# Attention and feed-forward on one core: the causal mask added to the row maxima, two scalings on ScalarE, and new orders of the engines

### What is the reference?

```python
q, k, v = layernorm(x), ctx, ctx
ig, fg = gates(concat(q, k, v))                       # per token and head
log_f_cum = cumsum(log_sigmoid(fg))
log_D = where(lower_triangle, log_f_cum[t] - log_f_cum[s] + ig[s], -inf)
D = exp(log_D - max(log_D))
C = (q @ k.T / 8) * D
h = (C / (max(|sum(C)|, exp(-max_log_D)) + 1e-6)) @ v
x = x + head_norm(h) * norm_w
z = fp4(layernorm(x))
x = x + fp4(silu(z @ fp4(w_gate).T) * (z @ fp4(w_up).T)) @ fp4(w_down).T
```

### What does the change do?

`hidden` is a constant of 64 columns, 0 on and below the diagonal and 3.0e38 above it. GpSimd adds it to the row maxima `mb` before ScalarE forms `exp(bias - mb)`, so that `D` comes out with zeros above the diagonal; the two selects on `D` go. The scaling of the old state and that of the values (`vk`) move, in the turns, from GpSimd to ScalarE, eight activations each with a scale per partition. The orders of operations of SyncE, ScalarE, GpSimd and VectorE within a turn are new (TensorE's stays), with loads of the context one turn earlier; the lists of the start and the end follow. `pool_St_old` and `pool_vk` still serve the start. The lists of the start and the end are left out here.

```diff
--- before.py
+++ after.py
         pick = sb("pick", [P, 2, 3 * GR])
-        mhalf = sb("mhalf", [P, NH])
+        mhalf = sb("mhalf", [P, NH]); hidden = sb("hidden", [P, S2])
...
@@ -459,35 +459,33 @@
         def sp_turn(e, u):
             tn = Tile(u + 1)
             t0 = Tile(u)
-            t1 = Tile(u - 1)
             t2 = Tile(u - 2)
             t5 = Tile(u - 5)
             t6 = Tile(u - 6)
             t8 = Tile(u - 8)
             t9 = Tile(u - 9)
             t11 = Tile(u - 11)
+            if t0.live(NT):
+                sp_xh_out(e, t0)
             if t8.live(NT):
                 sp_xqT(e, t8)
+            if tn.live(NT):
+                sp_x_in(e, tn)
             if t6.live(NT):
                 sp_wb_in(e, t6)
-            if t1.live(NT):
-                sp_c_in(e, t1)
             if t0.live(NT):
-                sp_xh_out(e, t0)
-            if tn.live(NT):
-                sp_x_in(e, tn)
+                sp_c_in(e, t0)
+                sp_xz_in(e, t0)
             if t2.live(NT):
                 sp_rows_out(e, t2)
-            if t0.live(NT):
-                sp_xz_in(e, t0)
+            if t5.live(NT):
+                sp_mb_in(e, t5)
+            if t9.live(NT):
+                sp_hqT(e, t9, 0)
             if t11.live(NT):
                 sp_stored(e, t11)
             if t9.live(NT):
-                sp_hqT(e, t9, 0)
                 sp_hqT(e, t9, 1)
-            if t5.live(NT):
-                sp_mb_in(e, t5)
-            if t9.live(NT):
                 sp_hqT(e, t9, 2)

...
         def act_D(e, t):
-            e.wait_ge(S_["mb_in"], t.of(32, 31))
+            e.wait_ge(S_["mask"], t.done())
...

+        def act_St_old(e, t):
+            e.wait_ge(S_["wb_in"], t.of(32, 31))
+            e.wait_ge(S_["u"], t.done())
+            for b in range(2):
+                for c in range(HC):
+                    i = e.activation(St[t.p][:, b, c, :], St[t.p][:, b, c, :], ACT.Identity, scale=wb[:, b, c, S2 - 1:S2])
+            i.then_inc(S_["St_old"], 1)
+
+        def act_vk(e, t):
+            e.wait_ge(S_["vc"], t.done())
+            e.wait_ge(S_["cols"], t.quads())
+            if t.has(1):
+                e.wait_ge(S_["st_mm"], t.done(1))
+            for h in range(NH):
+                i = e.activation(vk[:, 2 * (h % HC) + h // HC, :], vc[t.parity][:, 2 * (h % HC) + h // HC, :], ACT.Identity, scale=col(3, t)[:, h:h + 1])
+            i.then_inc(S_["vk"], 1)
+
...
             t9 = Tile(u - 9)
-            if t0.live(NT):
-                act_xh(e, t0)
-            if t6.live(NT):
-                cn_load(e, t6)
-            if t9.live(NT):
-                act_hz(e, t9, 1)
+            if t9.live(NT):
+                act_hz(e, t9, 2)
+            if t7.live(NT):
+                act_nm2(e, t7)
+            if t9.live(NT):
+                act_hz(e, t9, 0)
             if t2.live(NT):
                 act_warp(e, t2)
             if t7.live(NT):
-                act_nm2(e, t7)
+                act_sq2(e, t7)
+            if t9.live(NT):
+                act_hz(e, t9, 1)
+            if t7.live(NT):
+                act_x1c(e, t7)
+                act_var2(e, t7)
+            if tn.live(NT):
+                act_ln1_sum(e, tn)
             if t2.live(NT):
                 act_cols(e, t2)
-            if t9.live(NT):
-                act_hz(e, t9, 0)
-            if t7.live(NT):
-                act_sq2(e, t7)
-                act_x1c(e, t7)
-                act_var2(e, t7)
             if t8.live(NT):
                 act_silu(e, t8, 0)
-            if t9.live(NT):
-                act_h_hi(e, t9, 0)
-            if t1.live(NT) and t1.slot % 4 == 3:
-                e.preload_act_table_set(EXP_LN)
-            if tn.live(NT):
-                act_ln1_sum(e, tn)
-            if t9.live(NT):
-                act_hz(e, t9, 2)
-                act_h_hi(e, t9, 1)
             if t6.live(NT):
                 x1_load(e, t6)
+            if tn.live(NT):
+                act_ln1_mean(e, tn)
+            if t9.live(NT):
+                act_h_hi(e, t9, 0)
+            if t6.live(NT):
+                act_vk(e, t6)
+            if t8.live(NT):
+                act_silu(e, t8, 1)
             if t1.live(NT):
                 act_gpart(e, t1)
+            if t9.live(NT):
+                act_h_hi(e, t9, 1)
             if t7.live(NT):
                 act_xz(e, t7)
+            if tn.live(NT):
+                act_ln1_sq(e, tn)
             if t1.live(NT):
                 act_f_abs(e, t1)
                 act_f_neg(e, t1)
                 act_mean(e, t1)
+            if t9.live(NT):
+                act_h_hi(e, t9, 2)
+            if t1.live(NT) and t1.slot % 4 == 3:
+                e.preload_act_table_set(EXP_LN)
+            if t1.live(NT):
                 act_f_exp(e, t1)
+                act_ig(e, t1)
+            if tn.live(NT):
+                act_ln1_var(e, tn)
+            if t1.live(NT):
                 act_f_log(e, t1)
-            if t9.live(NT):
-                act_h_hi(e, t9, 2)
-            if t1.live(NT):
-                act_ig(e, t1)
             if t8.live(NT):
-                act_silu(e, t8, 1)
+                act_silu(e, t8, 2)
             if t6.live(NT):
+                act_uc(e, t6, 0)
                 act_uc(e, t6, 1)
-                act_uc(e, t6, 0)
+                act_sq(e, t6)
             if tn.live(NT):
-                act_ln1_mean(e, tn)
-            if t6.live(NT):
-                act_sq(e, t6)
+                act_xh(e, tn)
             if t7.live(NT):
                 act_x_hi(e, t7)
-            if t8.live(NT):
-                act_silu(e, t8, 2)
-            if tn.live(NT):
-                act_ln1_sq(e, tn)
-                act_ln1_var(e, tn)
+            if t6.live(NT):
+                act_St_old(e, t6)
             if t5.live(NT):
+                cn_load(e, t5)
                 act_D(e, t5)

         def act_start(e):
...
                 e.wait_ge(S_["hn"], t.done(1))
             e.tensor_tensor(sch[:, :], ve[:, :], mhalf[:, :], ALU.pow).then_inc(S_["sch"], 1)

-        def pool_mask(e, t, k):
-            e.wait_ge(S_["D"], t.done())
-            if k == 0:
-                e.wait_ge(S_["mask"], t.of(2, 0))
-            part = mb_D[0:S2 * (k + 1), 1, :, :]
-            e.affine_select(out=part, in_=part, compare_op=ALU.is_ge, fill=0.0, base=S2 * k,
-                            pattern=[[0, NH], [1, S2]], channel_multiplier=-1).then_inc(S_["mask"], 1)
+        def pool_mask(e, t):
+            if t.at_start(0):
+                e.wait_ge(S_["fill"], 9)
+            e.wait_ge(S_["mb_in"], t.of(32, 31))
+            e.tensor_tensor(mb, mb, hidden[:, :].unsqueeze(1).broadcast_to([P, NH, S2]), ALU.add).then_inc(S_["mask"], 1)
...
                             pattern=[[-1, P]], channel_multiplier=1).then_inc(S_["const"], 1)
+            e.memset(hidden[:, :], 0.0).then_inc(S_["fill"], 1)
+            for k in (1, 0):
+                e.wait_ge(S_["fill"], 8 - k)
+                part = hidden[0:S2 * (k + 1), :]
+                e.affine_select(out=part, in_=part, compare_op=ALU.is_ge, fill=3.0e38, base=S2 * k,
+                                pattern=[[1, S2]], channel_multiplier=-1).then_inc(S_["fill"], 1)

         def pool_pick(e):

...
@@ -1290,42 +1317,33 @@

         def pool_turn(e, u):
             tn = Tile(u + 1)
+            t5 = Tile(u - 5)
             t6 = Tile(u - 6)
             t7 = Tile(u - 7)
-            t8 = Tile(u - 8)
             t9 = Tile(u - 9)
             if t9.live(NT):
+                pool_hx(e, t9, 2)
                 pool_hx(e, t9, 0)
+                pool_hx(e, t9, 1)
             if t6.live(NT):
-                pool_mask(e, t6, 1)
+                pool_vc(e, t6)
+                pool_xw(e, t6)
             if t7.live(NT):
                 pool_rs2(e, t7)
-            if t6.live(NT):
-                pool_mask(e, t6, 0)
             if t9.live(NT):
                 pool_h_qs(e, t9, 0)
-                pool_hx(e, t9, 2)
-            if t6.live(NT):
-                pool_vc(e, t6)
-            if t9.live(NT):
                 pool_h_qs(e, t9, 1)
-            if t6.live(NT):
-                pool_xw(e, t6)
-            if t9.live(NT):
                 pool_h_qs(e, t9, 2)
-            if t6.live(NT):
-                pool_vk(e, t6)
-                pool_St_old(e, t6)
+            if tn.live(NT):
+                pool_ln1_rs(e, tn)
+                pool_ln1_nb(e, tn)
             if t7.live(NT):
                 pool_x_qs(e, t7)
+            if t5.live(NT):
+                pool_mask(e, t5)
             if t6.live(NT):
                 pool_sch(e, t6)
                 pool_un(e, t6)
-            if tn.live(NT):
-                pool_ln1_rs(e, tn)
-                pool_ln1_nb(e, tn)
-            if t8.live(NT):
-                pool_hx(e, t8, 1)

         def pool_start(e):
```

(206 more changed lines are left out.)

### Where does the old version spend its time?

How to read it: one execution, slowest core, us unless ns; L and a number is a source line. 1 busy time by engine, 2 the same in 40 slices (tenths; PEclk the granted TensorE clock), 3 DMA queues, 4 the chain that set the end, 5 groups by cost and what they waited for, 6 DMA issues and landing times. The chain is left out here.

```text
span 2025.6 us, 47354 instructions
## 1 busy us (share of the span) xinstructions
PE 1707.2 (84%) x16257; PEld 897.4 (44%) x16257; DVE 1861.4 (92%) x3327; ACT 1174.6 (58%) x2700; POOL 1220.1 (60%) x1260
## 2 busy tenths in 40 slices
PE   3556889889889888889988888898898898889998
PEld 3433444444444444444444444444444444444444
DVE  7885989999898999989999998989999899999996
ACT  7774565556556556555655655565565565556542
POOL 7874565566465656656565655656656565566663
PEclk9578999999899999999999998999999999999999
DMA  6343545555464554555555455555645555543433
GB/s 194 95 94 83 119 101 121 113 118 117 102 130 102 119 119 105 123 110 121 107 120 121 104 119 114 114 107 115 124 103 121 110 115 109 123 97 85 92 77 70
DMA packets 652608, 224.38 MB, mean 111 GB/s; under 512 B 586672, under 2 KB 608688, under 8 KB 652368
## 3 DMA queue, kind: packets, MB, share of 16 engines
q1 hardware_dynamic: 577488, 189.88, 44.7%
q10 hardware_dynamic: 74880, 31.48, 6.1%
HBM read 123.57 MB, written 31.85 MB: 77 GB/s over the span
## 5 line engine op out<-in xcount | busy, mean ns | idle before, releaser
L546 PE MATMUL bank<-wgTh,xqT 128*128 128x512 f16 (+1 forms) x1536 | 572.2, 373 | 183.6 <-DVE stage L1410 144.9
L546 PE MATMUL bank<-wuTh,xqT 128*128 128x512 f16 (+1 forms) x1536 | 569.4, 371 | 0.0
L1172 POOL TENSOR_TENSOR stage<-stage,hs 128x512 f32<-128x512 f32 (+1 forms) x192 | 213.4, 1111 | 295.6 <-DVE stage L1391 294.3
L546 PEld LDWEIGHTS bank<-wgTh,xqT 128*128 128x128 f16 x1536 | 153.6, 100 | 367.9 <-DVE stage L1410 167.8
L546 PE MATMUL bank<-wuTl,xqT 128*128 128x512 f16 (+1 forms) x768 | 284.6, 371 | 0.0
L546 PE MATMUL bank<-wgTl,xqT 128*128 128x512 f16 (+1 forms) x768 | 284.3, 370 | 0.0
L703 PE MATMUL bank<-wdTh,work 128*128 128x512 f16 x704 | 268.5, 381 | 12.3 <-DMA work<-stage 12.0
L704 PE MATMUL bank<-wdTl,work 128*128 128x512 f16 x704 | 267.7, 380 | 0.0
L705 PE MATMUL bank<-wdTh,work 128*128 128x512 f16 x704 | 267.6, 380 | 0.0
L1431 DVE TENSOR_SCALAR xs<-xam,rs 128x32 f32<-128x32 f32 x64 | 240.9, 3764 | 2.2
L1227 POOL TENSOR_TENSOR stage<-stage,hinv 128x512 f32<-128x512 f32 (+1 forms) x192 | 210.1, 1107 | 32.8 <-DVE hinv L1490 26.2
(11 more groups left out here) (212 smaller groups left out, 3807.3 us busy)
## 6 DMA issues: line engine op xcount, KB each, us to landing
wb<-warp_dram SPq DMA_DIRECT2D x128, 128.0 KB, 3.5
mb_D<-max_dram SPq DMA_DIRECT2D x128, 128.0 KB, 3.0
out_dram<-ob SPq DMA_DIRECT2D x128, 128.0 KB, 2.5
xb<-in_x_dram SPq DMA_DIRECT2D x120, 128.0 KB, 2.7
cn<-in_ctx_dram ACTq DMA_DIRECT2D x240, 64.0 KB, 3.2
x<-in_x_dram ACTq DMA_DIRECT2D x120, 128.0 KB, 2.8
xh_dram<-xb SPq DMA_DIRECT2D x55, 256.0 KB, 2.2
xzb<-xh_dram SPq DMA_DIRECT2D x220, 64.0 KB, 2.5
```

The source lines that it names most:

```text
L546: i = e.matmul(o[:, 0:width], x, w[:, c, n0:n0 + width], start=first and k < 2, stop=last and k >= 4)
L1172: e.tensor_tensor(blocks(hx[:, n0:n0 + w]), blocks(hx[:, n0:n0 + w]), per_block(hs2[:, n0 // BLOCK:(n0 + w) // BLOCK]), ALU.mult).then_inc ...
```

### How long did it take before?

| what | before |
|---|---|
| time, median of 3 runs | 2027.55 us (2026.6 to 2029.23) |
| the profiled execution: its time, its span | 2027.31 us, 2025.6 us |
| TensorE matmul busy | 1707.2 us (84%) |
| VectorE busy | 1861.4 us (92%) |
| ScalarE busy | 1174.6 us (58%) |
| GpSimd busy | 1220.1 us (60%) |
| DMA queue q1, share of 16 engines | 44.7% |
| granted clock of TensorE, mean | 0.95 |

### Faster or slower?

The kernel now needs 10.2% less time.

| what | before | after |
|---|---|---|
| time, median | 2027.55 us | 1822.61 us (1817.56 to 1822.83) |
| ratio | | 0.8982, 95% interval 0.8966 to 0.8999 |
| the profiled execution's span | 2025.6 us | 1821.0 us |
| TensorE busy / idle | 1707.2 / 318.4 us | 1654.3 / 166.7 us |
| VectorE busy / idle | 1861.4 / 164.2 us | 1576.5 / 244.5 us |

Idle is the span less the busy time. The kernel is faster by 205 us, 10%: TensorE's idle time fell by 152 us and its busy time by 53 us, with as many instructions (16257). From 900 to 1200 us the mean granted clock is 1.00 of 2.4 GHz where it was 0.97; how much of the 53 us is the clock was not measured apart. VectorE lost 285 us of busy time without losing an operation, and is idle 80 us more.

What follows compares the result with a forecast made beforehand. The prediction took VectorE, held up by GpSimd, to pace the turn, with TensorE nearly full. A gain of 1.4 us over 61 turns gave 2027 - 85 = 1942, taken as 1950 us, range 1890 to 2030.

Steps and rivals of the forecast that it cites:

- VectorE paces the turn and stands in `xs` until GpSimd pauses: In the repeating turn, VectorE sets the pace; `xs` takes 3518 ns in the mean, standing until GpSimd's seven back-to-back operations end.
- The change frees `xs` by moving it far behind the run: In VectorE's order, `xs` moves to where GpSimd tends to wait for others; about 3 us of it go.
- Taking work off GpSimd: In GpSimd's turn, two selects and two scalings leave and a mask addition comes: net, the selects and one 1073 ns operation.
- The size: 3 us of `xs` go, half comes back, 1.4 us a turn, 85 us: Per turn, about 3 us of `xs` go, half returns in `hs2`, `xt`, `xs` or ScalarE waits; 61 x 1.4 = 85 us.
- TensorE's wait of 2.8 us a turn as the room: In each turn TensorE waits some 2.8 us for VectorE's gate and up products, room enough for the 1.4 us gain.
- The other side: ScalarE's 4 us in order delay VectorE: Sixteen added ScalarE operations delay VectorE's products and the old state; at 0.5 us a turn more, 2058 us; slower: chance 0.16.

### Why the direction was right and the size wrong

**The main cause of the gain.** In the kernel before, some of VectorE's operations stood still through a whole run of GpSimd work. `xs`, the small scaling of 32 numbers, took 240.9 us of the span and takes 15.6 after the change. What made them wait to the end of the run, and not for one operation of it, was a select on 64 partitions near the run's head. GpSimd at one such place of the kernel before:

```profile
1010.07 0.97 POOL L1180 TENSOR_TENSOR rs<-ss,mhalf 128x1 f32<-128x1 f32 x1 [4.27 <-ACT ss L831]
1011.00 0.65 POOL L1159 TENSOR_SCALAR_AFFINE_SELECT mb_D<-mb_D 64x512 f32<-64x512 f32 x1
1011.63 1.05 POOL L1172 TENSOR_TENSOR stage<-stage,hs 128x512 f32<-128x512 f32 x1
```

Four more operations follow without a pause, and `xs`, begun within the select, ends with the last of them. In the 48 turns between 300 and 1750 us `xs` stood like this 35 times, for 5.5 us each; in the other 13 the rounding step `h_q` stood in that run. With the select put one place earlier, ahead of the small power `rs2` (the first line), with no operation removed and no other order changed, `xs` takes 505 ns in the mean and the kernel 1852.84 us: 176 of the 205 us. The change takes that select out of the turn altogether.

Point by point:

- *VectorE paces the turn and stands in `xs` until GpSimd pauses.* Right for the kernel before, though not because the run had no pause: with the select moved the run is as unbroken, and `xs` gets in after one operation. TensorE's wait for VectorE's products of gate and up halves was 144.9 us over the span and is 5.6 after the change; VectorE's busy time fell by 285 us with as many instructions (3327). The Trainium skill, "GPSIMD Engine Reference", section Specifications, says that GpSimd shares its SBUF interfaces with VectorE and contends with VectorE instructions in a two-port mode or with two SBUF inputs. The traces agree where they can show it: the rounding steps, with two inputs in SBUF, stood, while the transposes of `xT`, with one input, took 701 ns before and 698 after. `xs` has one such tensor and a scalar per partition as inputs, and no run shows whether it ran in a two-port mode.
- *The change frees `xs` by moving it far behind the run.* Wrong as the cause. With `xs` alone moved the kernel takes 2007 us: `xs` is down to 241 ns, but the next scaling `xt` rises from 16 to 114 us and `h_q` from 178 to 256. Whatever came next stood there.
- *Taking work off GpSimd.* It counted the selects as load to be removed, and load was worth less than the select's place. With the two scalings alone on ScalarE the kernel takes 1988.69 us, 40 us less than before, and `xs` 5.1 us in the mean; with the mask's new form as well, 1848.55 us. Keeping all of GpSimd's work and moving the small select gives 1852.84.
- *The size: 3 us of `xs` go, half comes back, 1.4 us a turn, 85 us.* This is the step that failed, and in it the term of what goes. The gain is 205 us, 205 / 61 = 3.4 us a turn. The sum had only `xs`, with 3 us a turn or 183 us. `xs` lost 225 us; the same stall sat in `h_q`, which lost 54 us. The rounding step `x_t` lost another 36 (80.3 to 43.8): it had stood beside one operation of GpSimd, the scaling `vk`, and the select has no part in that, as `x_t` still takes 88.4 us with the select alone moved. What came back in `hs2`, `un` and `nq` was 31 + 36 + 35 = 102 us, near the forecast of 1.6 us a turn or 98 us, though the prediction had no row for it. With many smaller differences VectorE's busy time fell by 285 us, 4.7 us a turn. The prediction took the wait of one operation for the whole contention.
- *TensorE's wait of 2.8 us a turn as the room.* Nearly right for the wait: TensorE's idle time fell by 152 us, 2.5 us a turn, where the forecast used half of the room. It left out the busy time, which fell by another 53 us; the mean granted clock in 900 to 1200 us rose from 0.97 to 1.00, and the gate matmuls took 373 ns in the mean in that stretch and 362 in the kernel after.
- *The other side: ScalarE's 4 us in order delay VectorE.* The 4 us came (24.3 + 22.3 us in 300 us, about 12 turns), and VectorE does wait for ScalarE's copies `uc`, 76 us over the span. By then TensorE is the bound, and its longest waits are for transfers: 48 us for `xqT` over the span, against the 5.6 for VectorE's products. With the new orders and none of the ScalarE scalings the kernel takes 1829.24 us, within 7 us of the change.

The causes do not add up. The new orders alone, with the old operations, give 1829.24 us, and the new operations in the old orders 1848.55, each nearly the whole gain. The new operations take the select away, and the new orders leave only `vc` and `xw` behind it before the next power `rs2`; then TensorE bounds the kernel: 289.7 us of 300 busy in the kernel after, 286.4 with the orders alone. What both together add over the moved select is 30 us of 1853.

### What carries over to other kernels?

Look in the groups for small VectorE operations whose mean is many times their least time, and read in the timeline which GpSimd operation they end with, and what heads its run. Before moving the operation that stands, try to move what heads the run: here one swap was worth 9%, and moving the victim 1%. VectorE's busy share of 92% held at least 285 of 1861 us that no operation needed, so count such time over all operations, not for the worst alone.

### What did the runs show of the hardware?

- The same five GpSimd operations, at the same lengths, let a waiting VectorE operation in after one of them (0.84 us) when the run began with `rs2`, and held it to their end (5.51 us) when the select on 64 partitions stood between. The held operation need not begin within the select: with `xs` moved away, `xt` began 0.6 us after its end and stood 4.50 us, to the end of the run. That an unbroken run does not hold VectorE as such is shown; what it is in the select is not. Its partition count and its kind were not varied one by one.
- It isn't a rule for every select in front. With GpSimd's order alone changed, both selects lay ahead of `vc` and `xw`, and at 1025 to 1030 us rounding steps got in one after the other (`vc` and `xw` then took 1.46 and 1.71 us and not 1.03 and 1.26). With the new orders alone, behind the same two selects, `hs2` stood from the middle of `vc` to the end of `xw`, 1.88 us. What tells these two apart is open.
- Reciprocals, reductions and transposes on VectorE kept their times beside GpSimd work: `hinv` took 692 ns in the mean in the kernels before and after, `cT` 698 and 692.
